# Layer-norm statistics of two batches in one interleaved instruction, with the scalars made on GpSimd

## What was changed

`bn_stats` writes count, mean and sum of squared deviations of the even elements and then of the odd ones. Before, one instruction takes one batch's row, and `bn_aggr` joins the two halves. Now one instruction takes the rows of both batches of a pair, read alternately (element d of batch 0, element d of batch 1, element d + 1 of batch 0, ...), so the even half is one batch and the odd half the other, and nothing has to be joined. GpSimd reads mean and sum of squares directly: it adds `n * eps`, takes the power of -1/2, and multiplies by the root of n, which is one instruction more for each norm. Of the last pair, the sum `y` keeps its separate statistics and `bn_aggr`; its scalars go through the same five instructions. Four more constants are set at the start, ahead of the identity matrix's `affine_select`.

```diff
             pool.memset(eps[:, :], EPS)
+            for rows, n in ((slice(0, 2), DT), (slice(2, 6), P)):
+                pool.memset(counts_eps[:, rows], EPS * n)
+                pool.memset(counts_root[:, rows], float(n) ** 0.5)
...
-                pool.tensor_tensor(var_eps, mv[:, :, 1], eps[:, 0:rows], ALU.add).then_inc(var_done, 1)
+                pool.tensor_tensor(var_eps, squares, counts_eps, ALU.add).then_inc(var_done, 1)
                 pool.wait_ge(var_done, p + 1)
-                pool.tensor_tensor(rstd, var_eps, minus_half[:, 0:rows], ALU.pow).then_inc(rstd_done, 1)
+                pool.tensor_tensor(power, var_eps, minus_half[:, 0:rows], ALU.pow).then_inc(power_done, 1)
+                pool.wait_ge(power_done, p + 1)
+                pool.tensor_tensor(rstd, power, counts_root, ALU.mult).then_inc(rstd_done, 1)
                 pool.wait_ge(rstd_done, p + 1)
-                pool.tensor_tensor(prod, mv[:, :, 0], rstd, ALU.mult).then_inc(prod_done, 1)
+                pool.tensor_tensor(prod, mean, rstd, ALU.mult).then_inc(prod_done, 1)
...
+                pool.wait_ge(in_bn_done, p + 1)
+                stats = in_bn[:, w].rearrange("p i b s -> p (i b) s")
...
-            def aggregate_y(w):
+            def aggregate_last_y():
+                dve.wait_ge(last_bn_done, 1)
                 for b in range(2):
-                    last = dve.bn_aggr(y_mv[:, w, b, :], y_bn[:, w, b, :])
-                last.then_inc(y_mv_done, 1)
+                    last = dve.bn_aggr(last_mv[:, b, :], last_bn[:, b, :])
+                last.then_inc(last_mv_done, 1)
...
-                if is_pair(t - 2) and not (after_last or last_y):
-                    aggregate_y(w)
...
                 if is_pair(t + 3):
                     dve.wait_ge(loaded[(s + 3) % RING], 12 * (t + 3 - (s + 3) % RING) + 48)
-                    for b in range(2):
-                        dve.bn_stats(in_bn[:, v, b, :], x_all[:, bass.ds(t + 3, 1), b, :])
+                    wait_pairs(dve, in_norm_ready, t + 3 - 1)
+                    dve.bn_stats(in_bn[:, v, 0].rearrange("p b s -> p (b s)"),
+                                 x_all[:, bass.ds(t + 3, 1), :, :].rearrange("p o b d -> p d (o b)"))
...
                 if is_pair(t + 3):
-                    for i in range(4):
-                        last = dve.bn_stats(in_bn[:, v, 2 + i, :], raw[:, (s + 3) % RING, i // 2, i % 2, :])
+                    for a in range(2):
+                        last = dve.bn_stats(in_bn[:, v, 1 + a].rearrange("p b s -> p (b s)"),
+                                            raw[:, (s + 3) % RING, a, :, :].rearrange("p b d -> p d b"))
                     last.then_inc(in_bn_done, 1)
-
-                    wait_pairs(dve, in_norm_ready, t + 3 - 1)
-                    dve.wait_ge(in_bn_done, t + 3 + 1)
                 if is_pair(t) and not last_max:
                     invert_sums(t, w)
-                if is_pair(t + 3):
-                    for i in range(6):
-                        last = dve.bn_aggr(in_mv[:, v, i, :], in_bn[:, v, i, :])
-                    last.then_inc(in_mv_done, 1)
...
                         dve.wait_ge(y_ready, p + 1)
-                        for b in range(2):
-                            last = dve.bn_stats(y_bn[:, v, b, :], y[:, (s - 1) % RING, b, :])
-                    last.then_inc(y_bn_done, 1)
+                        wait_pairs(dve, y_norm_ready, p - 1)
+                        dve.bn_stats(y_bn[:, v].rearrange("p b s -> p (b s)"),
+                                     y[:, (s - 1) % RING].rearrange("p b d -> p d b")).then_inc(y_bn_done, 1)
```

More of the change, by code:

```diff
@@ L78, in xattn_kernel @@
         minus_half = sb("minus_half", [P, 6])
-        eps = sb("eps", [P, 6])
+        eps = sb("eps", [P, 2])
+        counts_eps = sb("counts_eps", [P, 6])
+        counts_root = sb("counts_root", [P, 6])
         one = sb("one", [P, 6])
@@ L115, in xattn_kernel @@
         y = sb("y", [P, RING, 2, DT])
-        in_bn = sb("in_bn", [P, 2, 6, 6])
-        in_mv = sb("in_mv", [P, 2, 6, 2])
+        in_bn = sb("in_bn", [P, 2, 3, 2, 3])
         in_var_eps = sb("in_var_eps", [P, 2, 6])
+        in_power = sb("in_power", [P, 2, 6])
         in_rstd = sb("in_rstd", [P, 2, 6])
@@ L121, in xattn_kernel @@
         in_offset = sb("in_offset", [P, 2, 6])
-        y_bn = sb("y_bn", [P, 2, 2, 6])
-        y_mv = sb("y_mv", [P, 2, 2, 2])
+        y_bn = sb("y_bn", [P, 2, 2, 3])
+        last_bn = sb("last_bn", [P, 2, 6])
+        last_mv = sb("last_mv", [P, 2, 2])
         y_var_eps = sb("y_var_eps", [P, 2, 2])
+        y_power = sb("y_power", [P, 2, 2])
         y_rstd = sb("y_rstd", [P, 2, 2])
@@ L170, in xattn_kernel @@
         f_first_done, out_first_ready = sem("f_first_done"), sem("out_first_ready")
-        in_bn_done, in_mv_done = sem("in_bn_done"), sem("in_mv_done")
-        in_var_done, in_rstd_done = sem("in_var_done"), sem("in_rstd_done")
+        in_bn_done = sem("in_bn_done")
+        in_var_done, in_power_done, in_rstd_done = sem("in_var_done"), sem("in_power_done"), sem("in_rstd_done")
         in_prod_done, in_norm_ready = sem("in_prod_done"), sem("in_norm_ready")
-        y_bn_done, y_mv_done = sem("y_bn_done"), sem("y_mv_done")
-        y_var_done, y_rstd_done = sem("y_var_done"), sem("y_rstd_done")
+        y_bn_done, last_bn_done, last_mv_done = sem("y_bn_done"), sem("last_bn_done"), sem("last_mv_done")
+        y_var_done, y_power_done, y_rstd_done = sem("y_var_done"), sem("y_power_done"), sem("y_rstd_done")
         y_prod_done, y_norm_ready = sem("y_prod_done"), sem("y_norm_ready")
@@ L298, in _, with norm_scalars @@
                                base=0, pattern=[[-1, P]], channel_multiplier=1).then_inc(ident_made, 1)
-            def norm_scalars(p, mv, mv_done, var_eps, var_done, rstd, rstd_done, prod, prod_done, offset, ready):
-                pool.wait_ge(mv_done, p + 1)
-                rows = var_eps.shape[1]
-                pool.tensor_tensor(var_eps, mv[:, :, 1], eps[:, 0:rows], ALU.add).then_inc(var_done, 1)
+            def norm_scalars(p, squares, mean, counts_eps, counts_root, var_eps, var_done, power, power_done,
+                             rstd, rstd_done, prod, prod_done, offset, ready):
+                rows = offset.shape[1]
+                pool.tensor_tensor(var_eps, squares, counts_eps, ALU.add).then_inc(var_done, 1)
                 pool.wait_ge(var_done, p + 1)
-                pool.tensor_tensor(rstd, var_eps, minus_half[:, 0:rows], ALU.pow).then_inc(rstd_done, 1)
+                pool.tensor_tensor(power, var_eps, minus_half[:, 0:rows], ALU.pow).then_inc(power_done, 1)
+                pool.wait_ge(power_done, p + 1)
+                pool.tensor_tensor(rstd, power, counts_root, ALU.mult).then_inc(rstd_done, 1)
                 pool.wait_ge(rstd_done, p + 1)
-                pool.tensor_tensor(prod, mv[:, :, 0], rstd, ALU.mult).then_inc(prod_done, 1)
+                pool.tensor_tensor(prod, mean, rstd, ALU.mult).then_inc(prod_done, 1)
                 pool.wait_ge(prod_done, p + 1)
@@ L312, in in_norm_scalars @@
             def in_norm_scalars(p, w):
-                norm_scalars(p, in_mv[:, w], in_mv_done, in_var_eps[:, w], in_var_done, in_rstd[:, w],
-                             in_rstd_done, in_mean_rstd[:, w], in_prod_done, in_offset[:, w], in_norm_ready)
-            def y_norm_scalars(p, w):
-                norm_scalars(p, y_mv[:, w], y_mv_done, y_var_eps[:, w], y_var_done, y_rstd[:, w],
-                             y_rstd_done, y_mean_rstd[:, w], y_prod_done, y_offset[:, w], y_norm_ready)
+                pool.wait_ge(in_bn_done, p + 1)
+                stats = in_bn[:, w].rearrange("p i b s -> p (i b) s")
+                norm_scalars(p, stats[:, :, 2], stats[:, :, 1], counts_eps[:, :], counts_root[:, :], in_var_eps[:, w],
+                             in_var_done, in_power[:, w], in_power_done, in_rstd[:, w], in_rstd_done,
+                             in_mean_rstd[:, w], in_prod_done, in_offset[:, w], in_norm_ready)
+            def y_norm_scalars(p, w):
+                if is_last(p):
+                    pool.wait_ge(last_mv_done, 1)
+                    squares, mean, add, root = last_mv[:, :, 1], last_mv[:, :, 0], eps[:, :], one[:, 0:2]
+                else:
+                    pool.wait_ge(y_bn_done, p + 1)
+                    squares, mean = y_bn[:, w, :, 2], y_bn[:, w, :, 1]
+                    add, root = counts_eps[:, 0:2], counts_root[:, 0:2]
+                norm_scalars(p, squares, mean, add, root, y_var_eps[:, w], y_var_done, y_power[:, w], y_power_done,
+                             y_rstd[:, w], y_rstd_done, y_mean_rstd[:, w], y_prod_done, y_offset[:, w], y_norm_ready)
             pool.wait_ge(half_made, 1)
@@ L586, in period @@
                     ac_low(t, v)
[L587 to L590, removed]
-                    aggregate_y(w)
+                if last_y:
+                    aggregate_last_y()
                 if is_pair(t - 4):
@@ L661, in period @@
```

(3 more changed lines are left out.)

## The program it belongs to

```python
def _ln(x, g, b):
    mu = jnp.mean(x, axis=-1, keepdims=True)
    var = jnp.var(x, axis=-1, keepdims=True)
    return (x - mu) * jax.lax.rsqrt(var + EPS) * g + b

def _cma(x1, x2, ...):
    x1n = _ln(x1, ln1_g, ln1_b)
    x2n = _ln(x2, ln2_g, ln2_b)
    q, k, v = x1n @ Wq + bq, x2n @ Wk + bk, x2n @ Wv + bv
    attn = jax.nn.softmax(jnp.einsum('bqe,bke->bqk', q, k) * scale, axis=-1)
    return jnp.einsum('bqk,bke->bqe', attn, v) @ Wo + bo

out_a = _cma(text, audio, ...)          # text = x, audio = ctx_512
out_v = _cma(text, video, ...)          # video = fside_BxSxS_0
output = out_a + out_v + text
residual = output
output = _ln(output, ln_g, ln_b) @ fc_W + fc_b
return output + residual
```

## Baseline

| what | value |
|---|---|
| time, median of three | 277.7 us (277.42 to 277.88) |
| profiled execution, span | 277.6 us |
| TensorE matmul busy | 268.6 us, 97% |
| VectorE busy | 229.9 us, 83% |
| ScalarE busy | 215.7 us, 78% |
| GpSimd busy | 190.9 us, 69% |
| `bn_stats` of 256 elements (`y`), one | 419 ns |
| `bn_stats` of 128 elements (`raw`), one | 278 ns |
| `bn_aggr` of the inputs, 6 in a period, one | 150 ns |
| GpSimd's `in_var_eps`, `in_mean_rstd`, `in_offset`, one | 199 to 201 ns |
| TensorE clock granted | 1.00 of full throughout (windows over the whole span) |

### Its profile

The page is one execution under the profiler, slowest core; times in us unless marked ns, Lnnn a source line. Parts: engine busy times, 40 slices in busy tenths (PEclk is TensorE's granted clock), DMA queues, the critical chain, the costliest instruction groups (busy, mean ns, idle before and its releaser), DMA issues.

```text
span 277.6 us, 7661 instructions
## 1 busy us (share of the span) xinstructions
PE 268.6 (97%) x2254; PEld 263.0 (95%) x2254; DVE 229.9 (83%) x766; ACT 215.7 (78%) x596; POOL 190.9 (69%) x424
## 2 busy tenths in 40 slices
PE   6999999999999999999999999999999999999884
PEld 6887899999999999999999999999999999999864
DVE  3676889988988889889898898989898898966593
ACT  2666898889888888889888888888988888886641
POOL 1578588777788777777778777777778877753130
PEclk9999999999999999999999999999999999999999
DMA  6954220433333232343333232333343311001112
GB/s 197 333 149 120 77 78 1 116 115 118 113 113 99 66 101 76 112 113 113 113 113 109 70 92 90 94 113 113 113 113 113 101 50 40 14 26 39 41 53 98
DMA packets 36882, 27.22 MB, mean 98 GB/s; under 512 B 2305, under 2 KB 36865, under 8 KB 36866
## 3 DMA queue, kind: packets, MB, share of 16 engines
q1 hardware_dynamic: 36866, 27.03, 32.5%
HBM read 18.63 MB, written 8.39 MB: 97 GB/s over the span
## 4 chain that ended last, share of the span: by engine, by line
PE 85%; ACT 3%; POOL 3%; issue 3%; DMA 2%; DVE 2%; SPq 1%; DVEq 0%; POOLq 0%; ACTq 0%
PE bank_s L817 10%; PE bank_ac L827 9%; PE bank_f L750 5%; PE bank_f L761 5%; PE bank_u L843 5%; PE bank_u L848 5%; PE bank_f L751 5%; PE bank_y L859 5%; PE bank_y L863 5%; PE bank_y L858 5%; PE bank_u L844 5%; PE bank_pT L740 5%; PE bank_xT L795 5%; PE bank_ac L783 5%; PE bank_cT L806 5%
## 5 line engine op out<-in xcount | busy, mean ns | idle before, releaser
L347 POOL TENSOR_TENSOR attn<-exps,inv_sum 128x512 f32<-128x512 f32 x31 | 32.3, 1042 | 38.0 <-DVE inv_sum L573 37.9
L340 POOL TENSOR_SCALAR cn<-raw,in_rstd,in_offset 128x128 f32<-128x128 f32 x128 | 56.7, 457 | 0.4
L433 ACT ACTIVATE exps<-bank_s,neg_max 128x128 f32<-128x128 f32 x128 | 45.2, 371 | 2.0 <-DVE neg_max L557 2.0
L306 POOL TENSOR_TENSOR in_rstd<-in_var_eps,minus_half 128x6 f32<-128x6 f32 x32 | 42.4, 1324 | 2.5
L399 ACT ACTIVATE yT_hi<-bank_ac 128x512 fp32r<-128x512 f32 x29 | 17.3, 598 | 33.9 <-PE bank_ac L783 33.9
L447 ACT ACTIVATE yn<-y,y_offset,y_rstd 128x256 f32<-128x256 f32 x63 | 35.1, 622 | 2.6 <-POOL y_offset L310 2.6
L420 ACT ACTIVATE xn<-x_all,in_offset,in_rstd 128x256 f32 (+1 forms) x64 | 35.3, 614 | 2.2 <-POOL in_offset L310 2.1
L843 PE MATMUL bank_u<-xT_hi,m_hi 128*128 128x256 f32 x128 | 35.8, 302 | 0.1
L827 PE MATMUL bank_ac<-attnT,cn 128*128 128x128 f32 x256 | 34.0, 276 | 0.2 <-DVE yT_lo L562 0.2
L750 PE MATMUL bank_f<-f_hi,yT_hi 128*128 128x256 f32 x126 | 32.6, 282 | 1.4 <-ACT yT_hi L399 1.4
L817 PE MATMUL bank_s<-cT,uT 128*128 128x128 f32 x256 | 33.9, 275 | 0.0
(11 more groups left out here) (133 smaller groups left out, 771.8 us busy)
## 6 DMA issues: line engine op xcount, KB each, us to landing
x_all<-in_x SPq DMA_DIRECT2D x32, 256.0 KB, 2.9
out<-result SPq DMA_DIRECT2D x31, 256.0 KB, 2.2
raw<-in_ctx SPq DMA_DIRECT2D x32, 128.0 KB, 2.8
raw<-in_fside SPq DMA_DIRECT2D x32, 128.0 KB, 3.0
wq<-in_Wq SPq DMA_DIRECT2D x2, 256.0 KB, 3.8
wkv<-in_Wkv SPq DMA_DIRECT2D x2, 256.0 KB, 5.5
wo<-in_Wo SPq DMA_DIRECT2D x1, 512.0 KB, 6.3
wf<-in_fc_W SPq DMA_DIRECT2D x1, 256.0 KB, 5.9
```

The source lines that it names most:

```text
L306: pool.tensor_tensor(rstd, var_eps, minus_half[:, 0:rows], ALU.pow).then_inc(rstd_done, 1)
L340: last = pool.tensor_scalar(cn[:, r, a, b, :], raw[:, r, a, b, :], in_rstd[:, w, i:i + 1], in_offset[:, w, i:i + 1], ALU.mult, ALU.add)
L433: last = act.activation(exps[:, w, i, :], bank_s[:, i * P:(i + 1) * P], ACT.Exp, bias=neg_max[:, w, i:i + 1], accum_out=exp_sum[:, w, i:i ...
```

## Timing with the edit

The kernel needs nearly the same time, 0.30% more.

The changed kernel takes 278.72 us (median of 17, 277.96 to 279.57) against 277.7 us for the kernel before (median of 17 in the same comparison). The ratio is 1.0030, with a 95% interval of 1.0022 to 1.0039: slower by about 0.3%, where no change was forecast. (The two medians alone are 0.37% apart; the ratio and its interval are taken from all 17 executions of each.)

A forecast was written before the change was run, and what follows sets the result against it. The prediction took TensorE, busy throughout the loop, to bound the kernel. With no change in the loop, +0.27 us in the ramp and -0.27 us in the tail summed to no change: 277.6 us, range 277.0 to 279.0.

The forecast's parts named there:

- In the loop TensorE sets the time: Loop, 40 to 240 us: TensorE is busy for all 200 us, so savings on VectorE and GpSimd become idle time.
- TensorE should not notice: Loop: the change touches only VectorE and GpSimd, so TensorE's time stays the same; only the ends can move.
- VectorE and GpSimd: Loop: VectorE loses about 1 us a period; GpSimd gains two instructions, about 0.55 us, fitting its 1.26 us wait.
- Ramp: Kernel's start: TensorE waits 0.38 us for yn behind GpSimd's scalars; one more there costs up to 0.27 us.
- Tail: Kernel's end: without the aggregation scalars come earlier, so TensorE's wait for yn of the second-last pair goes, -0.27 us.
- The rival: Loop: alternate reads halve the statistics' rate, VectorE gains 1.7 us, loses 1 us, holds up TensorE; about 280 us, chance 0.15.

## Afterwards

### Why the prediction was wrong

The forecast was no change, 277.6 us; measured were 278.72 us against 277.7, slower by 0.30% (0.22 to 0.39%). That lies inside the stated range of 277.0 to 279.0 us, but for a cause that the forecast did not hold.

**The main cause is the place of the tiles in SBUF, not the new instructions.** The change declares two new constants and smaller statistics tiles, and so moves the weights (`m`, `o`, `f`) by 64 bytes and the transposed activations (`xT`, `acT`, `yT`) by -32 bytes. TensorE's matmuls on float32r tiles (F32R: the products into `bank_u`, `bank_y` and `bank_f`, 12 each in a period) have the same code before and after. They then take 40 ns a period more (the period goes from 7.760 to 7.800 us), 1.05 us over the 26 periods compared. With the changed instructions and every large tile at its old byte, the period is 7.760 us again and the kernel takes 277.74 us, ratio 0.9990 (0.9978 to 1.0002). With the old instructions and every large tile at its new byte, it is 7.793 us and 278.9 us, ratio 1.0035 (1.0018 to 1.0051): 33 of the 40 ns come with the places alone. The other 7 ns appear only with the new instructions at the new places, and their cause is open.

**The step that failed** is the first one: "In the loop TensorE sets the time", and the change "touches only these two others", so the loop should keep its period and "TensorE should not notice". That TensorE sets the time held; that its own time was therefore fixed did not follow. The forecast put the change of TensorE's own stages at nothing, and they changed by +40 ns a period. TensorE was busy for 200 of 200 us in both traces, so the busy share said that it did not wait, and not that its instructions kept their duration. The declarations of the tiles, which the forecast did not mention, were the part that counted.

**What was right: VectorE and GpSimd.** About 1 us a period was to go from VectorE, and about 0.55 to come to GpSimd. In the loop VectorE's busy time fell from 6.93 to 6.18 us a period (178.67 us in 25.77 periods of 7.760 us, 158.56 us in 25.64 of 7.800), 0.75 less, and GpSimd's rose from 5.97 to 6.38, 0.41 more. Both are less than forecast (busy time leaves out the gaps of some 0.07 us between GpSimd's instructions, which the 0.55 held). GpSimd's wait for the reciprocal fell from 1.26 to 0.74 us. Neither bounds the loop.

**Ramp and tail: the net nearly held, the parts did not.** The forecast was +0.27 us in the ramp, one more scalar instruction on the way to TensorE's wait for `yn`, and -0.27 us in the tail, where TensorE waited for `yn` of the second-last pair. The run with the changed instructions at the old places (277.74 us) shows the two alone, against a second trace of the kernel before, which has the same period.

- *Ramp.* The wait for `yn` grew only from 0.38 to 0.43 us, and its transposes started no later (37.16 us against 37.20). The loss came by another path. GpSimd's `in_offset` starts 0.47 us later (40.06 against 39.59), ScalarE waits 0.54 us for it ahead of `xn` where it did not wait before, and so makes `acT_hi` later, and VectorE then `acT_lo` (the two parts of the transposed attention output). TensorE waits for `acT_lo` inside one `bank_y` stage, which lasts 1.69 us instead of 1.41. So VectorE's row maximum of the fifth pair, at the start of the loop, comes 0.22 us later (48.10 against 47.88). It is luck that this is near the forecast 0.27: the wait that was named is not the one that grew.
- *Tail.* The wait for `yn` went, as forecast, but it was worth more: 0.44 us from the start of the stage ahead of it to the transposes (1.84 to 1.40 us), where the row showed 0.27 us of idle time. The transposes start at 266.78 us instead of 267.00, although the loop had ended 0.22 us later.

The net is 0.2 us in favour of the change, and the interval of that run's ratio (0.9978 to 1.0002) includes no change. In the changed kernel itself the same comparison gives +0.21 us by the fifth pair, +1.04 in the 26 periods and about -0.3 behind them, together about the 1.0 us by which its span is longer (277.0 against 276.0).

**The rival was wrong too.** The way to a slower kernel that was named, at 0.15, was that reading two batches alternately halves the rate of the statistics. It doesn't: 256 alternate elements take 424 ns against 419 in a row, and 512 take 705 to 709 ns, on the line that 278 ns for 128 and 419 ns for 256 in a row lead to (701 ns). The Trainium skill ("SBUF — State Buffer", Door 1) says that each access that crosses to a new 16-byte line pays a penalty; every step of these reads does (the batches lie 512 or 1,024 bytes apart), and VectorE's statistics in fp32 show no such penalty here. The kernel did get slower, for another reason than the rival's.

**What stays open** is why the places act. The seven kernels fit one pattern: the summed time of `bank_y` and `bank_f` follows the distance between the starts of their two operands (`o` and `f` against `acT` and `yT`, all float32r).

| start of `o`, `f`, modulo 128 | start of `acT`, `yT`, modulo 128 | difference, modulo 128 | `bank_y` + `bank_f`, ns a period | instructions |
|---|---|---|---|---|
| 96 | 64 | 32 | 2804 | old |
| 96 | 64 | 32 | 2804 | new |
| 96 | 32 | 64 | 2832 | old |
| 64 | 0 | 64 | 2830 | new |
| 32 | 32 | 0 | 2849 | new |
| 32 | 32 | 0 | 2850 | old |
| 32 | 64 | 96 | 2877 | new |

Equal differences give equal sums, within 3 ns, with either set of instructions. That the difference itself is the rule was read from these runs afterwards, and no run was made to test it. Nor do these runs single out TensorE's operands: the shifts also moved tiles that the other engines read and write meanwhile (`x_all`, `y` and `cn` with the weights, `xn` and `exps` with `xT`). `bank_u` (1475 to 1505 ns) follows its own order, and its place does not even fix its time: in the changed kernel with the rear tiles shifted back by 32 bytes it takes 1496, 1492 and 1449 ns in turn, over and over, though its operands lie at the same bytes modulo 128 in every period. What makes it so, no trace here shows.

### What to carry to other kernels

When TensorE is busy throughout, compare the starts of its stages in one period, before and after, ahead of looking for a wait: here a pace that changed with no wait and a granted clock of 1.00 came from the places of the tiles and not from the other engines' instructions. A change that adds or shrinks a small tile moves every tile declared behind it; to judge the change by its instructions, declare new tiles last, or pad so that the large tiles keep their bytes, and treat a gain or loss of a few tenths of a per cent as placement until that run is made. And compare spans only together with the times: in the first trace of the kernel before the first row maximum came 1.55 us later than in the second, which hid a loss of 1 us behind a shorter span.

### What the runs showed of the hardware that was not expected

- The pace of the F32R matmuls of 128x128 by 256 columns hung on the bytes at which the large tiles start in SBUF: the 24 of `bank_y` and `bank_f` took 2804 to 2877 ns a period, 2.6% apart, in kernels with the same TensorE code. The kernel with 2877 ns took 279.25 us, where the kernel before, with 2804, took 277.86 us in the same comparison. That the two operands' starts are what counts fits all seven kernels but was not tested by itself.
- The fp32 matmuls and transposes did not react: the 8 of `bank_ac` took 812 to 813 ns in every trace, although the starts of their operands `attnT` and `cn` differed by 0, 32, 64 or 96 bytes modulo 128, and each group of 4 transposes took 435 to 437 ns. (`bank_s` took 893 to 894 ns, but its two operands always moved together.)
- `bn_stats` on two rows read alternately costs what it costs on one row of the same length (424 against 419 ns for 256 elements).
